# Attention and expert kernel: x, h and the attention output are split in token order and turned by DMAs, and the attention step is reordered

## The edit

- The input of the attention, h, is multiplied by its norm weight in token order (GpSimd), split into a float16 high and low part in token order, and turned by `dma_start_transpose` (two for each step). xn for the router and the shared expert is split in token order and turned the same way (two for each step), and so is the attention output ahead of the projection (two for each step). TensorE's `xn_turn` and `o_turn` are gone, with the ScalarE copies out of PSUM behind them.
- The split xn is also what the routed experts gather, so that stage no longer splits its rows; four gathers are in flight where there were two.
- Scores fill four whole PSUM banks (two calls for each u, of 128x1024) where they filled half of each in four calls of 128x512.
- The state's mask moves from VectorE to four ScalarE copies of the diagonal blocks; the state's decay is done ahead of its update.
- All five queues have a new order in the attention step.

```diff
     BANKS = 3
-    FRONT = ["xnT0", "xnT1", "q0", "q1", "rt", "k0", "k1", "v0", "v1"]
-    STEP = ["xnT0", "xnT1", "kTr0", "ot0", "kv0", "q0", "q1", "kTr1", "ot1", "rt", "onT0", "k0", "kv1", "k1", "proj0",
-            "onT1", "v0", "v1", None, None, "proj1"]
-    LAST = ["kTr0", "ot0", "kv0", "kTr1", "ot1", "onT0", "kv1", "proj0", "onT1", "proj1"]
+    FRONT = ["q0", "q1", "rt", "k0", "k1", "v0", "v1", None, None]
+    STEP = ["kTr0", "ot0", "kTr1", "kv0", "ot1", "q0", "q1", "k0", "rt", "k1", "v0", "proj0", "kv1", "v1", "proj1"]
+    LAST = ["kTr0", "ot0", "kTr1", "kv0", "ot1", "proj0", "kv1", "proj1"]
...
+            def turn_h(q, par):
+                n = 2 * q + par
+                if not (isinstance(n, int) and n == 0):
+                    wait_apart(sp, S["v_ready"], 2 * n, S["sp_passed"])
+                for u in range(B):
+                    wait_apart(sp, S["hl_ready"], 2 * n + u + 1, S["sp_passed"])
+                    sp.dma_start_transpose(hT[:, u], hs[:, u].rearrange("p a c -> p (a c)")).then_inc(hT_in[u], 16)
+            def turn_x(q, par):
+                n = 2 * q + par
+                if not (isinstance(n, int) and n < 2):
+                    wait_apart(sp, S["logits_ready"], n - 1, S["sp_passed"])
+                    wait_apart(sp, xT_out[par], 16 * q, S["sp_passed"])
+                for u in range(B):
+                    wait_apart(sp, S["xlow_ready"], 2 * n + u + 1, S["sp_passed"])
+                    sp.dma_start_transpose(x16[:, par, u], xs[:, u].rearrange("p a c -> p (a c)")).then_inc(xT_in[u], 16)
...
+            def turn_y(u, q, par):
+                n = 2 * q + par
+                wait_apart(sp, S["yl_ready"], 2 * n + u + 1, S["sp_passed"])
+                sp.dma_start_transpose(yT[:, u], ys[:, u].rearrange("p a c -> p (a c)")).then_inc(yT_in[u], 16)
...
             def step(q, par, front, norm):
...
+                if front:
+                    turn_h(*after(q, par))
+                    turn_x(*after(q, par))
+                    store_xs(*after(q, par))
+                    sp.wait_ge(S["wmax_ready"], n)
+                    load_weights(*after(q, par))
+                else:
                     for g in range(2):
                         load_group(sp, k, g)
                 sp.wait_ge(S["x1_ready"], 2 * n)
                 load_xr(q, par)
+                for u in range(B):
+                    turn_y(u, q, par)
+                store_x1(0, q, par)
                 if front:
-                    store_xn(*after(q, par))
-                    sp.wait_ge(S["wmax_ready"], n)
-                    load_weights(*after(q, par))
-                for u in range(B):
-                    if u == 1 and front:
-                        store_xT(*after(q, par))
-                    sp.wait_ge(S["x1_ready"], 2 * n + u + 1)
-                    dst = x1_steps[n] if isinstance(n, int) else x1_steps[bass.ds(n, 1)][0]
-                    sp.dma_start(dst[:, u], x1[:, u]).then_inc(x1_out[u], 16)
+                    store_xT(*after(q, par))
...
-            def xn_turn(i, q, par, st):
-                n = 2 * q + par
-                pe.wait_ge(S["xn_ready"], 2 * n + 2)
-                bank, done = fill(pe, f"xnT{i}", st)
-                for kk in range(2):
-                    for u in range(B):
-                        a = (2 * kk + u) * P
-                        ins = pe.transpose(bank[:, a:a + P], xn[:, par, u, (2 * i + kk) * P:(2 * i + kk + 1) * P], ident[:])
...
-            def scores(u, q, par, sets):
-                n = 2 * q + par
-                if u == 0 and sets[0] == 0:
+            def scores(u, q, par, pair):
+                n = 2 * q + par
+                if u == 0 and pair == 0:
                     pe.wait_ge(S["q_ready"], 2 * n + 2)
                     pe.wait_ge(S["k_ready"], 2 * n + 2)
-                for s in sets:
-                    pair = s % 2
-                    pe.wait_ge(sc_free[pair], 4 * n + 2 * u + s // 2)
-                    for gg in range(2):
-                        for jj in range(2):
-                            g, j = 2 * (s // 2) + gg, 2 * pair + jj
-                            rows = slice(HD * j, HD * j + HD)
-                            ins = pe.matmul(sc[:, j, gg * P:(gg + 1) * P], kT[rows, par, g, u * P:(u + 1) * P],
-                                            qT[rows, par, g, u * P:(u + 1) * P], start=True, stop=True)
-                    ins.then_inc(sc_full[pair], 1)
+                pe.wait_ge(sc_free[pair], 2 * n + u)
+                for g in range(KT):
+                    for j in (2 * pair, 2 * pair + 1):
+                        rows = slice(HD * j, HD * j + HD)
+                        ins = pe.matmul(sc[:, j, g * P:(g + 1) * P], kT[rows, par, g, u * P:(u + 1) * P],
+                                        qT[rows, par, g, u * P:(u + 1) * P], start=True, stop=True)
...
-            def o_turn(u, q, par, st):
-                n = 2 * q + par
-                pe.wait_ge(S["on3_ready"], 2 * n + u + 1)
-                bank, done = fill(pe, f"onT{u}", st)
-                for g in range(KT):
-                    ins = pe.transpose(bank[:, g * P:(g + 1) * P], on3[:, u, g * P:(g + 1) * P], ident[:])
-                ins.then_inc(done, 1)
...
             def proj(u, q, par, st):
                 n = 2 * q + par
-                pe.wait_ge(S["yl_ready"], 2 * n + u + 1)
+                pe.wait_ge(yT_in[u], 16 * (n + 1))
                 bank, done = fill(pe, f"proj{u}", st)
                 for g in range(KT):
-                    for y in (yh, yl):
-                        ins = pe.matmul(bank[:], y[:, u, g, :], projT[:, g, :],
-                                        start=(g == 0 and y is yh), stop=(g == KT - 1 and y is yl))
+                    for a in range(2):
+                        ins = pe.matmul(bank[:], yT[:, u, a * KT + g, :], projT[:, g, :],
+                                        start=(g == 0 and a == 0), stop=(g == KT - 1 and a == 1))
...
             def step(q, par, front, norm):
                 st = (q, par, not front)
                 nxt = after(q, par)
-                if front:
-                    xn_turn(0, *nxt, st)
-                    xn_turn(1, *nxt, st)
                 k_turn(0, q, par, st)
-                scores(1, q, par, (0, 1))
+                scores(1, q, par, 0)
                 outputs(0, q, par, st)
-                scores(1, q, par, (2, 3))
+                scores(1, q, par, 1)
+                k_turn(1, q, par, st)
+                o_back(0, q, par)
                 outer(0, q, par, st)
-                o_back(0, q, par)
+                outputs(1, q, par, st)
                 if front:
                     project("q0", *nxt, st)
+                o_back(1, q, par)
+                if front:
                     project("q1", *nxt, st)
-                k_turn(1, q, par, st)
-                outputs(1, q, par, st)
+                    project("k0", *nxt, st)
+                    router(*nxt, st)
+                    project("k1", *nxt, st)
+                    project("v0", *nxt, st)
+                    scores(0, *nxt, 0)
+                proj(0, q, par, st)
                 if front:
-                    router(*nxt, st)
-                o_back(1, q, par)
-                o_turn(0, q, par, st)
-                if front:
-                    project("k0", *nxt, st)
+                    scores(0, *nxt, 1)
                 outer(1, q, par, st)
                 if front:
-                    project("k1", *nxt, st)
-                proj(0, q, par, st)
-                if front:
-                    scores(0, *nxt, (0, 1))
-                o_turn(1, q, par, st)
-                if front:
-                    project("v0", *nxt, st)
-                    scores(0, *nxt, (2, 3))
                     project("v1", *nxt, st)
                 proj(1, q, par, st)
...
             def x_high(q, par):
                 n = 2 * q + par
-                act.wait_ge(S["xnT_ready"], 2 * n + 2)
...
-                n = 2 * q + par
-                act.wait_ge(S["xnT_ready"], 2 * n + 2)
-                act.wait_ge(S["v_ready"], 2 * n)
-                for kk in range(KT):
-                    ins = act.activation(hh[:, kk], xnT[:, kk], ACT.Copy, scale=hw[:, kk:kk + 1])
-                ins.then_inc(S["hh_ready"], 1)
+                act.wait_ge(xs_out, 16 * n)
+                for u in range(B):
+                    act.wait_ge(S["xn_ready"], 2 * n + u + 1)
+                    act.wait_ge(xT_in[u], 16 * n)
+                    act.activation(xs[:, u, 0], xn[:, par, u], ACT.Copy).then_inc(S["xhigh_ready"], 1)
+            def h_high(u, q, par):
+                n = 2 * q + par
+                act.wait_ge(S["hn_ready"], 2 * n + u + 1)
+                act.wait_ge(hT_in[u], 16 * n)
+                act.activation(hs[:, u, 0], hn[:, u], ACT.Copy).then_inc(S["hh_ready"], 1)
...
+            def take_kv(u, q, par, st):
+                n = 2 * q + par
+                bank = filled(act, f"kv{u}", st)
```

(181 more changed lines are left out.)

270 lines of the change are left out of this document (126 added, 144 removed).

## What the kernel has to compute

```python
xn = layernorm(x)
h = rmsnorm(xn, qkv_norm_w)
q, k, v = split(h @ weight_quant(qkv_w).T)          # weights in {-1, 0, 1} times a scale
# for each chunk of 128 tokens and each head:
scores = einsum('bhtd,bhsd,hts->bhts', qi, ki, mask)
intra = einsum('bhts,bhsd->bhtd', scores, vi)
cross = einsum('bhtd,ht,bhde->bhte', qi, lam_t, S)
o = scale * (intra + cross)
S = lam_T * S + einsum('bhtd,ht,bhte->bhde', ki, lam_rev, vi)
attn = rmsnorm(rmsnorm(o, norm_w), proj_norm_w) @ weight_quant(proj_w).T
probs = softmax(xn @ w_gate); topk_w, topk_ids = top_k(probs, 2); topk_w /= topk_w.sum()
routed = einsum('te,eth->th', combine, silu_and_mul(xn @ w_gate_up[e]) @ w_down[e])
shared = silu_and_mul(xn @ w_sh_gate_up) @ w_sh_down
out = x + attn + routed + shared
```

## The kernel as it stood

| | |
|---|---|
| median of 3 runs | 1400.04 us (1399.59 to 1403.44) |
| the profiled execution: its own time, its span | 1401.92 us, 1400.2 us |
| mean granted TensorE clock | 0.973 |
| TensorE busy, matmul / weight load | 1281.1 us (91%) / 879.9 us (63%) |
| VectorE / ScalarE / GpSimd busy | 695.2 us (50%) / 514.0 us (37%) / 527.0 us (38%) |
| DMA packets, bytes | 174072, 195.06 MB, mean 139 GB/s |

### Its profile

The page is one execution under the profiler, slowest core; times in us unless marked ns, Lnnn a source line. Parts: engine busy times, 40 slices in busy tenths (PEclk is TensorE's granted clock), DMA queues, the critical chain, the costliest instruction groups (busy, mean ns, idle before and its releaser), DMA issues. The chain is left out here.

```text
span 1400.2 us, 29499 instructions
## 1 busy us (share of the span) xinstructions
PE 1281.1 (91%) x10418; PEld 879.9 (63%) x10418; DVE 695.2 (50%) x1606; ACT 514.0 (37%) x1034; POOL 527.0 (38%) x467
## 2 busy tenths in 40 slices
PE   1499999999999994999999969999999969999997
PEld 1477777667776673777777734444444447777775
DVE  4477877878878766883333322222222213333323
ACT  3444444444444434432323224544445411111111
POOL 0333344333444332024541035555554542444333
PEclk9699999999999997999999989999999989999999
DMA  5213443334433334524552358888888861443333
GB/s 173 95 60 129 154 145 109 109 131 142 161 109 109 131 125 162 180 93 105 107 138 102 33 136 183 188 194 190 186 191 186 192 190 65 179 164 135 135 136 121
DMA packets 174072, 195.06 MB, mean 139 GB/s; under 512 B 100976, under 2 KB 107248, under 8 KB 174000
## 3 DMA queue, kind: packets, MB, share of 16 engines
q1 hardware_dynamic: 158464, 156.17, 38.0%
q0 software_dynamic: 13328, 37.04, 10.0%
q10 hardware_dynamic: 2208, 0.82, 0.2%
HBM read 117.55 MB, written 56.77 MB: 124 GB/s over the span
## 5 line engine op out<-in xcount | busy, mean ns | idle before, releaser
L1269 PE MATMUL gu<-xT,WG 128*128 128x256 f16 x3072 | 350.3, 275 | 23.5 <-DMA x1s<-x_dram 11.8
L1269 PEld LDWEIGHTS gu<-xT,WG 128*128 128x128 f16 x3072 | 302.7, 99 | 74.8 <-DVE WD L1556 12.4
L1280 PE MATMUL rgu<-WG,raw 128*128 x876 | 215.1, 382 | 14.4 <-issue 10.9
L1695 DVE SCALAR_TENSOR_TENSOR actv<-gu,up_inv,sg 128x512 f32<-128x512 f32 x64 | 48.0, 751 | 252.8 <-ACT sg L1532 252.6
L1532 ACT ACTIVATE sg<-gu,gate_inv 128x512 f32<-128x512 f32 x64 | 43.9, 686 | 319.2 <-PE gu L1269 319.2
L1287 PE MATMUL yp<-WD,ah 128*128 128x512 f16 x512 | 152.3, 379 | 1.0 <-DVE al L1700 1.0
L1280 PEld LDWEIGHTS rgu<-WG,raw 128*128 128x128 f16 x876 | 86.1, 98 | 105.5 <-issue 23.2
L1850 POOL TENSOR_TENSOR xsp<-xg,xsp 128x512 f16<-128x512 f32 x75 | 86.7, 1157 | 105.2 <-ACT xsp L1918 105.2
L655 PE MATMUL ring<-hh,qkvT 128*128 128x256 f16 x512 | 116.4, 276 | 6.0 <-DVE hl L972 6.0
L1250 POOL DMA_INDIRECT xg<-xn_dram,idx x77 | 73.8, 958 | 123.9 <-POOL xsp L1850 66.4
L655 PE MATMUL ring<-hl,qkvT 128*128 128x256 f16 x512 | 116.4, 275 | 0.0
(11 more groups left out here) (237 smaller groups left out, 2163.2 us busy)
## 6 DMA issues: line engine op xcount, KB each, us to landing
y_dram<-raw SPq DMA_DIRECT2D x72, 256.0 KB
xl<-in_L_attn_x SPq DMA_DIRECT2D x16, 512.0 KB, 4.5
xn_dram<-xn SPq DMA_DIRECT2D x16, 512.0 KB, 6.4
wraw<-in_L_ffn_w_gate_up SPq DMA_DIRECT2D x16, 512.0 KB, 6.9
xT_dram<-x SPq DMA_DIRECT2D x16, 512.0 KB, 2.8
xr<-in_L_attn_x SPq DMA_DIRECT2D x16, 512.0 KB, 5.9
x_dram<-x SPq DMA_DIRECT2D x32, 256.0 KB, 2.1
xT<-xT_dram SPq DMA_DIRECT2D x16, 512.0 KB, 6.9
```

Of the source, the lines that this page charges most:

```text
L1269: ins = pe.matmul(gu[:, h, f * tokens:(f + 1) * tokens], w[:, kk, b, a0:a0 + P], x[:, kk, a], start=(kk == 0 and (a, b) == PASSES[0]), sto ...
L1280: ins = pe.matmul(gu[bank][:], x(kk, a), w[:, 0, kk, b, :], start=(i == 0), stop=(i == len(done) - 1))
L1695: v.scalar_tensor_tensor(out=actv[:, g % 2], in0=gu[g % 2][:, 1].rearrange("p (f t) -> p f t", f=FT), scalar=up_inv[:, 1:2], in1=sg[:], op ...
```

## On the chip

New time over old: 0.9717, so faster.

The changed kernel takes 1360.05 us (1357.4 to 1367.41) against 1400.37 us of before. The ratio is 0.9717, 95% interval 0.9676 to 0.9757: faster by 2.8%, 40 us. Its profiled execution took 1357.4 us, with a span of 1355.7 us.

The account below looks back on a forecast made before the run. TensorE was taken to bound the attention steps: removed turns save 36 us, and about 8 us of idle time won is cancelled by a longer start. That gave 1364 us, range 1340 to 1396, with faster at 0.83.

Parts of the forecast that it names:

- TensorE is the limit of the steps: Attention steps: TensorE sets the pace, busy 329.3 of 360 us, with VectorE at 277.7 and the others under half.
- The turns take 2.3 us a step: Attention steps: eight turns of xn (1.0 us) and eight of the output (1.3 us) leave TensorE, 36 us over about 15.5 steps.
- The wait for ScalarE's copy of v stays: Last projection of an attention step: the second v stays right ahead, so the wait for its evacuation, 9.6 us in the window, remains.
- A third of TensorE's idle time in the steps is won: Attention steps: of TensorE's 19 us idle in the window, 1.6 us a step, a third is won, about 8 us.
- as much is lost at the start: Start of the attention: the first h passes GpSimd, ScalarE, VectorE and a DMA, a loss set equal to the 8 us.
- The DMAs have room: Attention steps: six DMA turns add at most 14 us to a step whose DMA share is 0.39; that fits, near 0.8.
- At worst each projection waits 4 us more than it saves: Attention projections: output turns queue behind loads of x and weights; 16 steps then give about 1430 us; slower 0.11.
- The routed stage gives 1 us at most: Routed stage: TensorE runs at 138.3 of 140 us with unchanged matmuls, so freed ScalarE and GpSimd buy 1 us at most.

## Afterwards

### Why the kernel is faster by 40 us, and where the prediction was right or wrong

The main cause is that TensorE sets the attention step, and that the change takes sixteen 128x128 float32 turns off it in each step. In the timeline they took 1.94 us of a step of 29.45 us. Put back as sixteen extra turns of k, with all else of the change kept, they cost 1.75 us a step and 28 us in all (1360.05 to 1387.95 us). The prediction, 1364 us with a range of 1340 to 1396, named this as the main cause, and the measured 1360.05 us is near it. But its 36 us were all from the attention; between the two profiled executions the attention gave 30 us and the routed stage, with what follows it, 14.6 us.

- *TensorE is the limit of the steps, and nothing hides its turns.* Right. Added turns show up in full in the steady step.
- *The turns take 2.3 us a step, 36 us in all.* Mis-sized by 8 us: 28 us measured. The busy time of a group of four turns counts the last one's whole flight of about 0.28 us, part of which the next block's matmuls share. From start to start, four turns take 0.44 to 0.50 us. The Trainium skill, "TensorE: Matmul & The Clock Gate", section "Part 4: PE-mode transpose", gives about 275 ns for one turn of 128x128 (in bf16) within a kernel. The turns of this kernel, in float32, have means of 273 to 286 ns, which agrees; but in a row they follow each other every 0.11 to 0.13 us, and that is what they cost.
- *The wait for ScalarE's copy of v stays, because v still stands right ahead of the last projection.* Wrong, by 16 us. That wait was not for the order but for a PSUM bank: the old list put the last projection at place 20 and the second v at place 17 of three banks, so the one had to wait until the other was copied out. Without the four fills of the turns the list is shorter, and the projection takes another bank. With the shared bank alone put back, the wait returned in 15 steps (13.9 us), the step went from 26.95 to 28.04 us and the kernel to 1375.53 us, in one run.
- *Nothing was said of the scores.* They got dearer: eight matmuls of 32 rows take 1.10 us where they took 0.67, 0.93 us a step or 14 us in all. The old order ran over all four groups of 32 rows within each eight, the new one over two. With 16 matmuls spread over all four, and the full banks kept, they took 1.10 us together and the kernel 1348.88 us. Each row group writes its own PSUM bank here, and no run tells which of the two the rotation helps. The Trainium skill, "TensorE: Matmul & The Clock Gate", section "Part 3: Packing small matmuls — row/col tiling", says that matmuls on different row groups run at the same time in the array; this agrees with it, eight matmuls on two groups costing as much as sixteen on four.
- *A third of TensorE's idle time in the steps is won, and as much is lost at the start, where the first h passes three engines and a DMA.* Both were mis-sized. From 200 to 500 us TensorE idled 11.3 us before and 5.2 us after, so more than half was won, for the most part the wait for v above. The start costs nothing (67.2 us to the first router, 67.1 before). What is lost instead is 2.8 us in three uneven steps among the first six, and about 2.6 us at the end of the attention, where the projection waits 6.9 us for the output's turn by DMA with no other work left (before, it had three shorter waits there, 6.7 us together) and the load that opens the next stage is waited for 5.6 us longer.
- *The DMAs have room, a share near 0.8.* Right in that they have room: the share is 0.72, and the turns land in 3.2 to 4.0 us. The prediction's own terms do not give 0.8, though: 14 us on top of 0.39 of 29 us would be a share of 0.87 or more. The six turns cost about 8 us, by an estimate from 0.39 of a step of 29.45 us and 0.72 of one of 26.95 us.
- *At worst each projection waits 4 us more than it saves, which gives 1430 us.* This did not come; such waits are 8.3 us in all. Its sum is wrong too: 4 us more in each of 32 projections would be 128 us, and 1430 us is only 1.9 us a step. Still, the turns come only just in time: once the scores were made cheaper, these waits grew to 18.5 us, and of about 33 us saved at the scores 11 us came through.
- *The routed stage gives 1 us at most.* Wrong: it and what follows gave 14.6 us between the two profiled executions. The estimate took the 1.7 us that TensorE idled in a window of 140 us for the whole stage, which is 305 us long and had 3.6 us of it; the tiles gave 3.9 us, where TensorE had waited 3.4 us for turns behind the split on two engines. The end of the stage, which the window left out, gave 8.5 us: the old gathers ran ahead past the last tile, and the next stage began only after the last of them, with TensorE idle for 11.7 us against 3.25 now. The matmuls behind it gave 2.2 us more: in the kernel before the granted clock had fallen from 2.4 to 1.2 GHz (1.0 to 0.5 in the windows) while TensorE idled. One unused gather, issued at the same point in the new kernel, brought the idle time back to 11.2 us; the old kernel was not run without its own.

So the forecast came near partly by luck: a gain that was over-sized (by 8 us) and losses that were overlooked (14 us at the scores, about 5 us in uneven steps and at the end of the attention) met gains that were overlooked (16 us at v, 14.6 us in the routed stage and behind it).

### What to carry to other kernels

Where one engine sets the step, price what leaves it from start to start of its blocks, not by the busy time of a group, and look in the same list for every bank or buffer whose neighbours change. Order matmuls of 32 rows so that all four row groups take turns: sixteen took 1.10 us that way, and eight took as long on two groups. Read a stage's end as well as its middle. A prefetch that runs past the last item is not free when the stage waits for it: here one gather held the next stage back by 8 us.

### What the runs showed of the hardware that was not expected

- A gather issued by GpSimd and waited for at the end of its stage was followed by the next stage only 10.4 and 11.2 us after its issue, though the DMA engines were silent after 4 to 5 us. That the gather is what held it was shown by adding one to the new kernel; for the kernel before it is read from the pattern. The windows of the kernel before show the silence:

```profile
1130.00:1132.00 2.00, 0.00 (x0) 0.00 (x0) 0.00 (x0) 0.00 (x0) 0.00 (x0) 0.72 0.81 209
1132.00:1134.00 2.00, 0.00 (x0) 0.00 (x0) 0.00 (x0) 0.00 (x0) 0.00 (x0) 0.50 0.27 98
1134.00:1136.00 2.00, 0.00 (x0) 0.00 (x0) 0.00 (x0) 0.00 (x0) 0.00 (x0) 0.50 0.00 0
1136.00:1138.00 2.00, 0.00 (x0) 0.00 (x0) 0.00 (x0) 0.00 (x0) 0.00 (x0) 0.50 0.00 0
```

- Sixteen float32 matmuls of 32 rows that rotate over four row groups (each with a PSUM bank of its own) took 1.10 us, the time of eight on two. Sixteen in one row, eight on two groups and then eight on the other two, took 1.66 us.
- Six DMA turns cost the DMA engines, by an estimate, about 8 us a step: 0.72 of 26.95 us is 19.4 us, 0.39 of 29.45 us was 11.5 us, and the other transfers move the same bytes. That is 1.3 us of all engines for each turn of 128x1024 float16, and landing took 3.2 to 4.0 us.
